# Two-layer graph attention on one core: the last batch's rows, projection and row terms spread over six heads, values of one head at a time, the last batch's end in halves

### What is the reference?

```python
# layer 0 (one head)
h = x @ W
e = leaky_relu((h @ a1)[:, :, None] + (h @ a2)[:, None, :], 0.2)
x = layernorm(x + elu(softmax(where(adj > 0, e, NEG_BIG)) @ h))
# layer 1 (H = 8 heads of 16 features)
x_proj = einsum('bnd,hdf->bhnf', x, W)
e_src = einsum('bhnf,hf->bhn', x_proj, a_src)
e_dst = einsum('bhnf,hf->bhn', x_proj, a_dst)
e = leaky_relu(e_src[..., :, None] + e_dst[..., None, :], 0.2)
e = e + softplus(beta) * log(adj + 1e-6)
h = softmax(where(adj > 0, e, lowest)) @ x_proj
x = layernorm(x + h @ W_out.T)          # x: (8, 1024, 128)
```

### Which lines change?

Four things change. The work for the last batch of layer 0 gets PSUM banks that the heads don't use (`XT` and the third bank of `OUT`); its layer norm statistics come one head earlier, its copy of the transposed rows after the seventh head's comparisons, its row terms in heads 6 and 7, its tables in batch 1; VectorE and no longer ScalarE copies its projection to `xp`, and ScalarE takes five more comparisons of batch 0. GpSimd makes the values of one head at a time in four buffers, started by the mask two heads earlier. The last `combine` is done for seven heads and then for one. The residual goes into PSUM ahead of the last transposition, and copy, product, layer norm and store of the last batch go in two halves.

```diff
-AC0 = (5, 6, 4, 5, 4, 5, 4, 4)
+AC0 = (5, 6, 5, 5, 5, 5, 5, 6)
-T_FINISH, T_X1T, T_PROJ = 2, 3, 4
+T_FINISH, T_X1T, T_PROJ, T_ES = 2, 3, 4, 6
-        V = [sb(f"V{q}", [P, NT, 2, VW, 3]) for q in range(2)]
+        V = [sb(f"V{q}", [P, NT, VW, 3]) for q in range(4)]
+        def es_ps_t(b):
+            return HH[:, 2, 0:P] if is_last(b) else XT[:, 512:512 + P]
+        def proj_banks(b):
+            if is_last(b):
+                return [XT[:, 0:512], XT[:, 512:1024], OUT[:, 2, :]]
+            return [HH[:, k, :] for k in range(3)]
...
-            def values(b, g):
+            def values(b, h):
...
-                if not (isinstance(b, int) and m < 2):
-                    pool.wait_ge(hd_ps, n - 2)
-                if not (isinstance(b, int) and m < 1):
-                    pool.wait_ge(ccmp_v, n - 1)
-                v = V[g % 2]
+                if not (isinstance(b, int) and n < 4):
+                    pool.wait_ge(hd_ps, n - 3)
+                if not (isinstance(b, int) and n < 2):
+                    pool.wait_ge(hm_ok, n - 1)
+                v = V[h % 4]
...
 # ScalarE, batch 0 and 1 of layer 1
-                        if h == T_X1T + 1:
+                        if h == T_X1T + 2:
                             normalise(BS - 1, 1)
-                        if h == T_X1T + 2:
+                        if h == H - 1:
                             copy_x1T(BS - 1)
                             act.dma_start(x1_t[BS - 1], x1b[:]).then_inc(x1_st, 16)
-                        if h == T_PROJ + 2:
-                            copy_proj(BS - 1)
+                    if isinstance(b, int) and b == 1:
+                        if h == 2:
                             copy_es(BS - 1)
                             act.wait_ge(es_ok, BS)
                             act.dma_start(es_dram[BS - 1], es_row[:]).then_inc(es_st, 16)
-                    if isinstance(b, int) and b == 1 and h == 2:
-                        tables(BS - 1)
+                        if h == 3:
+                            act.wait_ge(x1_st, 16 * BS)
+                        if h == 4:
+                            tables(BS - 1)
...
 # VectorE, batch 0
-                        if h == T_FINISH:
+                        if h == T_FINISH - 1:
                             finish(BS - 1, 1, BS // 2 - 1)
-                        if h == T_PROJ + 1:
-                            proj(BS - 1, False)
-                        if h == T_PROJ + 2:
+                        if h == T_ES:
+                            proj(BS - 1)
+                        if h == T_ES + 1:
                             table_max(BS - 1)
-                        if h == H - 1:
+                        if h == H:
                             tables(BS - 1)
 # VectorE, the end
             parts(BS - 1, H - 2)
+            dve.wait_ge(hT_ps, BS - 1)
+            combine_last(0, H - 1)
             parts(BS - 1, H - 1)
-            combine(BS - 1)
-            finish1(BS - 1)
-            normalise1(BS - 1)
+            combine_last(H - 1, H)
+            dve.wait_ge(y_st, 16 * (BS - 1))
+            finish_last(0)
+            finish_last(1)
+            normalise_last(0)
+            normalise_last(1)
...
 # TensorE
-                if h % 2 == 0:
-                    pe.wait_ge(V_ok, b * (H // 2) + h // 2 + 1)
+                pe.wait_ge(V_ok, n + 1)
...
                         if h == T_PROJ:
-                            pe.wait_ge(red_ok, T_PROJ)
                             proj(BS - 1, BS)
-                            pe.wait_ge(xp_ok, BS)
+                        if h == T_ES:
                             transpose_es(BS - 1)
+                        if h == T_ES + 1:
                             spread_m8(BS - 1)
+                            pe.wait_ge(es_ok, BS)
...
-            transposes(BS - 1)
-            out_proj(BS - 1)
+            y1 = [OPb[t // 4][:, (t % 4) * D:(t % 4 + 1) * D] for t in range(NT)]
+            pe.wait_ge(xres_ld, BS * 16)
+            pe.wait_ge(y_ok, BS - 1)
+            for k in range(2):
+                mm(OPb[k], ident[:], xres[:, 4 * k:4 * k + 4, :], start=True, stop=False)
+            pe.wait_ge(last_hc, 2)
+            for t in range(NT):
+                last = nc.tensor.transpose(XT[:, t * P:(t + 1) * P], hc[:, t, :], ident[:])
+                if t % 4 == 3:
+                    last.then_inc(last_hT, 1)
+            for t in range(NT):
+                if t % 4 == 0:
+                    pe.wait_ge(last_cp, t // 4 + 1)
+                last = mm(y1[t], hT[:, t * P:(t + 1) * P], WoT[:], start=False, stop=t % 4 == 3)
+                if t % 4 == 3:
+                    last.then_inc(last_op, 1)
```

More of the change, by code:

```diff
@@ L177, in gnn_kernel, with M8, proj_thirds @@
         cs0_ps = HH[:, 2, 260:388]
-        cs1_ps = HH[0:1, 2, 300:428]
-        es_ps_t = XT[:, 512:512 + P]
-        M8 = XT[:, P:P + H]
+        def es_ps_t(b):
+            return HH[:, 2, 0:P] if is_last(b) else XT[:, 512:512 + P]
+        def M8(b):
+            return OUT[:, 2, 440:440 + H] if is_last(b) else XT[:, P:P + H]
+        def proj_banks(b):
+            if is_last(b):
+                return [XT[:, 0:512], XT[:, 512:1024], OUT[:, 2, :]]
+            return [HH[:, k, :] for k in range(3)]
+        def proj_thirds(b, w):
+            if not is_last(b):
+                return third(HH, w)
+            return [(XT[:].rearrange("p (k n) -> p k n", k=2)[:, :, 0:3 * w].rearrange("p k (t w) -> p k t w", w=w), 0, 6),
+                    (OUT[:, 2, 0:2 * w].rearrange("p (t w) -> p t w", w=w), 6, 8)]
         acc = [OUT[:, 0:2, :], HH[:, 0:2, :]]
@@ L232, in gnn_kernel @@
             ("hc_ok", "hT_ps", "hT_ok", "op_ps", "y_ok", "y_st", "xres_ld")]
+        last_hc, last_hT, last_cp, last_op, last_y, last_lnk = [sem(n) for n in
+            ("last_hc", "last_hT", "last_cp", "last_op", "last_y", "last_lnk")]
         k_lnk, t_lnk, mv1_ok, pt_lnk = [sem(n) for n in ("k_lnk", "t_lnk", "mv1_ok", "pt_lnk")]
@@ L431, in _ @@
             vl = Links(pool, v_lnk, 2)
-            def values(b, g):
[L436 to L439, removed]
+            def values(b, h):
+                n = b * H + h
+                vl.begin(n)
+                if h == 0:
                     pool.wait_ge(xp_ok, b + 1)
                     pool.wait_ge(bexp_ok, b + 1)
-                if not (isinstance(b, int) and m < 2):
-                    pool.wait_ge(hd_ps, n - 2)
-                if not (isinstance(b, int) and m < 1):
-                    pool.wait_ge(ccmp_v, n - 1)
-                v = V[g % 2]
[L447 to L454, removed]
+                if not (isinstance(b, int) and n < 4):
[3 more added lines that the diff above has]
+                v = V[h % 4]
+                vl.link(pool.tensor_tensor(v[:, :, :, 0].rearrange("p t (k f) -> p t k f", k=2),
+                                           xp[:, :, bass.ds(n, 1), :].to_broadcast([P, NT, 2, KW]),
+                                           BD[:, :, bass.ds(n, 1), :].rearrange("p t o k -> p t (o k)").unsqueeze(3)
+                                           .to_broadcast([P, NT, 2, KW]), ALU.mult))
+                hi = v[:].bitcast(BF16).rearrange("p t f (k u) -> p (t f) k u", u=2)[:, :, :, 1]
+                w = v[:].rearrange("p t f k -> p (t f) k")
                 vl.link(pool.tensor_tensor(w[:, :, 1], w[:, :, 0], hi[:, :, 0], ALU.subtract))
@@ L459, in l1_batch @@
             def l1_batch(b):
-                for g in range(H // 2):
-                    values(b, g)
+                for h in range(H):
+                    values(b, h)
                     if is_first(b):
-                        if g == T_FINISH // 2:
+                        if h == T_FINISH:
                             rsqrt_shift(BS - 1)
-                    elif g == H // 2 - 1:
+                    elif h == H - 1:
                         rsqrt(b - 1)
@@ L469, in _ @@
                 l1_batch(b)
-            rsqrt(BS - 1)
+            for g in range(2):
+                pt.begin(BS - 1 + g)
+                pool.wait_ge(mv1_ok, BS + g)
+                pt.link(pool.tensor_tensor(rstd_e[:, 4 * g:4 * g + 4], mv[:, 4 * g:4 * g + 4, 1],
+                                           lneps[:, 4 * g:4 * g + 4], ALU.add))
+                pool.tensor_tensor(rstd[:, 4 * g:4 * g + 4], rstd_e[:, 4 * g:4 * g + 4],
+                                   mhalf[:, 4 * g:4 * g + 4], ALU.pow).then_inc(rs1_ok, 1)
+                pt.end()
         @block.scalar
@@ L530, in copy_x1T @@
                 a.activation(xT[:], XT[:], ACT.Copy, accum_out=csx1[:]).then_inc(x1T_ok, 1)
[L532 to L539, removed]
             def copy_es(b):
@@ L544, in copy_es @@
                     act.wait_ge(es_st, b * 16)
-                a.activation(es_row[:], es_ps_t[0:NT * H], ACT.Copy).then_inc(es_ok, 1)
+                a.activation(es_row[:], es_ps_t(b)[0:NT * H], ACT.Copy).then_inc(es_ok, 1)
             def normalise(b, q):
@@ L680, in _ @@
             l1_batch(0)
```

(89 more changed lines are left out.)

### What did one profiled run look like?

How to read it: one execution, slowest core, us unless ns; L and a number is a source line. 1 busy time by engine, 2 the same in 40 slices (tenths; PEclk the granted TensorE clock), 3 DMA queues, 4 the chain that set the end, 5 groups by cost and what they waited for, 6 DMA issues and landing times.

```text
span 704.2 us, 24734 instructions
## 1 busy us (share of the span) xinstructions
PE 583.9 (83%) x10612; PEld 558.8 (79%) x10612; DVE 610.2 (87%) x1017; ACT 561.0 (80%) x648; POOL 245.2 (35%) x204
## 2 busy tenths in 40 slices
PE   3768798998898877497897987997997987997963
PEld 3468798898887777397897987997997987997962
DVE  2975788898995699869999999899999999899862
ACT  3856976697683698599999998998998997999600
POOL 5000310220222206146442671742652671655401
PEclk9889999999997999899999998998999998999996
DMA  6700023113206121323242242242252242241021
GB/s 218 219 1 1 13 78 93 47 45 91 62 2 185 33 94 48 107 96 94 92 150 71 90 143 88 85 150 69 88 155 83 76 152 93 86 132 62 3 61 30
DMA packets 57058, 61.35 MB, mean 87 GB/s; under 512 B 5760, under 2 KB 47744, under 8 KB 56960
## 3 DMA queue, kind: packets, MB, share of 16 engines
q1 hardware_dynamic: 39200, 50.90, 22.9%
q10 hardware_dynamic: 17760, 8.95, 4.7%
HBM read 50.66 MB, written 8.65 MB: 84 GB/s over the span
## 4 chain that ended last, share of the span: by engine, by line
DVE 32%; PE 12%; issue 10%; ACT 7%; DVEq 1%; POOLq 0%; ACTq 0%; POOL 0%
DVE Hm L948 11%; DVE C L938 10%; ACT C L572 7%; DVE Sb L977 6%; PE HH L1250 4%; DVE yout L1010 2%; PE HH L1252 2%; PE OUT L1250 1%; DVE Sb L988 1%; DVE Sb L989 1%; PE OUT L1252 1%; DVE stats L803 1%; PE XT L1259 1%; PE HH L1248 1%; PE HH L1269 1%
## 5 line engine op out<-in xcount | busy, mean ns | idle before, releaser
L572 ACT ACTIVATE C<-srow,cmpq 128x1024 uint8<-128x1024 f32 x363 | 378.9, 1138 | 0.7 <-ACT es_row L545 0.7
L948 DVE SCALAR_TENSOR_TENSOR Hm<-C,Gt 128x2048 int32<-128x2048 int32 x64 | 158.3, 2473 | 16.6 <-PE HH L1252 7.7
L1250 PE MATMUL HH<-V,Hm 128*128 128x102 bf16 x2048 | 146.5, 216 | 0.0
L448 POOL TENSOR_TENSOR V<-xp,BD 128x272 f32 (+1 forms) x64 | 77.2, 1227 | 193.6 <-PE HH L1252 174.7
L1250 PE MATMUL OUT<-V,Hm 128*128 128x102 bf16 x2048 | 137.6, 209 | 0.0
L1115 PE MATMUL OUT<-hA,Pt 128*128 128x129 f32 x1024 | 129.5, 283 | 6.8 <-DVE hp L822 6.8
L938 DVE TENSOR_SCALAR C<-srow,cmpq 128x1024 uint8<-128x1024 f32 x149 | 132.5, 935 | 0.1
L1115 PEld LDWEIGHTS OUT<-hA,Pt 128*128 128x128 f32 x1024 | 124.7, 198 | 8.7 <-issue 6.4
L1250 PEld LDWEIGHTS HH<-V,Hm 128*128 128x128 fp8e4 x2048 | 115.7, 100 | 0.0
L1250 PEld LDWEIGHTS OUT<-V,Hm 128*128 128x128 fp8e4 x2048 | 108.4, 97 | 0.2
L1252 PE MATMUL HH<-V,GtN 128*128 128x51 bf16 x2048 | 96.9, 188 | 0.0
(11 more groups left out here) (156 smaller groups left out, 732.1 us busy)
## 6 DMA issues: line engine op xcount, KB each, us to landing
srow<-es_scratch SPq DMA_DIRECT2D x64, 512.0 KB, 3.8
xin<-in_x_dram SPq DMA_DIRECT2D x8, 512.0 KB, 6.4
Pt<-in_adj_dram SPq DMA_DIRECT2D x8, 512.0 KB, 6.1
xres<-in_x_dram SPq DMA_DIRECT2D x8, 512.0 KB, 5.5
xres<-x_scratch ACTq DMA_DIRECT2D x8, 512.0 KB, 6.7
out_dram<-yout ACTq DMA_DIRECT2D x8, 512.0 KB, 3.6
x_scratch<-x1b SPq DMA_DIRECT2D x7, 512.0 KB, 3.8
cmpq<-cmps SPq DMA_DIRECT2D x16, 32.0 KB, 3.4
```

The source lines that it names most:

```text
L448: last = pool.tensor_tensor(v[:, :, e, :, 0].rearrange("p t (k f) -> p t k f", k=2), xp[:, :, bass.ds(n + e, 1), :].to_broadcast([P, NT, 2 ...
L572: last = a.activation(C[h % NC][:, c, :], srow[h % 4][:], ACT.Sigmoid, scale=STEEP, bias=cmpq[h // 4][:, h % 4, 0, c:c + 1])
L948: v.scalar_tensor_tensor(Hm[h % 2][:].rearrange("p t n -> p (t n)").bitcast(I32), C[h % NC][:].rearrange("p t n -> p (t n)").bitcast(I32), ...
L1250: mm(o, Hm[h % 2][:, c, t * P:(t + 1) * P], hi[:, c, :], start=False, stop=False)
```

### What were the times without the change?

| what | value |
|---|---|
| median of 3 runs | 704.29 us (702.32 to 705.43) |
| the profiled execution | 705.98 us; its span in the profile 704.2 us |
| busy: DVE, PE, ACT, POOL | 610.2, 583.9, 561.0, 245.2 us |
| load of the residual `xres`, issue to landing, median of 8 | 6.7 us |
| chain that ended last: DVE, PE, issue, ACT | 32%, 12%, 10%, 7% of the span |
| DVE busy in 300 to 345 us and 525 to 570 us | 39.22 and 44.73 of 45 us |

### What was predicted before the run?

VectorE was taken to set layer 1's pace, ScalarE nearly as full, except in batch 0 and at the end. 704 less 4 (batch 0), 6 (end) and 3 (values) gave 691 us, range 681 to 701 us.

### Did it help?

The edit saved 1.4% of the run time.

The changed kernel takes 694.44 us (median of 4 runs, 692.93 to 696.60) against 704.86 us for the kernel before (4 runs, 702.32 to 707.14): ratio 0.9855, 95% interval 0.9821 to 0.9889, 10.4 us less. The profiled execution took 693.91 us, its span is 692.1 us.

The account below looks back on a forecast made before the run.

Parts of the forecast that it names:

- The end: Last batch of layer 1: shorter waits for combined heads (about 3 us), product (about 2) and GpSimd (about 1), 6 us gained.
- The expected limit: At the end: VectorE's 7.6 us wait shrinks about 2 us, less than the residual product's length, since the residual's load lands late.
- The values: GpSimd starting one head's values at a mask's end: collisions grow or shrink about 1 us a batch; 3 us gained overall.
- The strongest rival: Each head's values always meet comparisons: 0.3 us more a head over 64 heads, 19 us, near 713 us; slower 0.09.
- Batch 0: Layer 1: new order removes VectorE's 5.5 us and ScalarE's 6.9 us waits, gives part back; 4 us gained.

### Why was the prediction right, and which step of it failed?

The forecast was 691 us (681 to 701), as 704 us less 4 us for batch 0, 6 us for the end and 3 us for the values; 694.44 us was measured, 10.4 us under before. That the sum was near is luck: one term with the wrong sign (batch 0, 7.4 us off) was made up for in good part by two that were too small (the values by 3.8 us, the end by 1.4 us). Each part put into the kernel alone gave: the end 7.4 us less, the values 6.8 us less, the spread of the last batch's work 3.4 us more. Together that is 10.8 us, each part known to about 2 or 3 us, so the parts add up. The main cause of the gain is thus two parts of nearly the same size, the end of the last batch and the time at which GpSimd makes its values; the spread took 3.4 of their 14.2 us away again.

**The end: right, a little small.** The forecast took 3 us from TensorE's wait for the combined heads, 2 us from VectorE's wait for the product and 1 us from the `pow`. Measured from the start of the last head's sum to the start of the statistics: 13.1 us before (680.36 to 693.46) and 7.9 us after (676.11 to 684.03), 5.2 us less; from there to the end of the normalise step 7.1 and 5.3 us; from there to the end 3.7 and 2.7 us. The expected limit was there: the residual's load landed 2.5 us after TensorE had become free.

**The values: right in kind, half in size.** The forecast saw that GpSimd's work and VectorE's lengthen each other and that the start after a mask would shift the collisions, and counted 3 us; 6.8 us were measured. It took the smaller pieces and the start as one thing. They are not: single heads started by a product took 703.8 us against 705.35 us before, no gain clear of noise; the old pairs started by a mask took 691.87 us, 13.5 us less. So the start alone makes the gain: that kernel differs from the one before in a single wait. With single heads, which make every head start anew, only half of it was seen; since the mask that starts them is another one too, it isn't shown that the split by itself costs the rest. Of 48 masks in the six batches behind batch 0, 16 took longer than 2.3 us before, 24 with single heads after a product, and 6 each with single heads and with pairs after a mask. The comparisons took 0.93 us in the mean before and 0.94 us with single heads after a mask, but 0.82 us with pairs after a mask. Over the six batches the pairs after a mask took 4.9 us off the masks and 11.9 us off the comparisons, put 8.0 us on the `combine`, whose inputs lie in SBUF, and VectorE stood still 0.9 us less. The Trainium skill, "SBUF — State Buffer", section "Who interferes with whom", says that a VectorE instruction with two SBUF inputs contends with a GpSimd instruction that reads SBUF, and that `tensor_reduce` on this chip never does. The traces agree: beside the mask, which has two inputs in SBUF, a subtraction took 3.08 us, and beside statistics from PSUM 1.14 us; the sum, a `tensor_reduce`, took 1.00 us beside GpSimd's products and 0.99 us without them. The subtraction that started at 492.09 us, beside a mask that ended at 494.15 us, ended 1.02 us behind that mask, near the 1.14 us that it takes undisturbed, as if it had stood until the mask was done. Since the sum reads PSUM here, no run shows whether it is the operation or its source that spares it.

**The strongest rival** was that each head's values would always meet comparisons, for 19 us. In part that happens: three comparisons beside them took 2.90 us against 2.06 us alone, and the mean comparison didn't shrink (0.93 to 0.94 us). But only five heads of eight have comparisons right behind the sum, and the masks that came free weighed more.

**Batch 0 (from layer 1's first mask to the first `combine`): wrong.** The step that failed is "the new order takes both out of that chain ... I count 4 us gained". It took both waits out, 5.5 us for a head and 6.9 us for the row terms, as read; and the cost that the forecast named, TensorE waiting for the copy that ScalarE makes after the seventh head's comparisons, came at 6.3 us, with 5.7 us of VectorE behind it. The stretch took 76.7 us against 76.3 us before, no gain in place of 4 us, although the new values alone make it 2.0 us shorter. What the step left out is the load queue. The broadcasts of the rows of all later batches stand behind one wait for the bounds of all eight batches, and these are the last thing that VectorE writes in the last batch's projection step. The queue's rows in the traces before and after:

```profile
292.49 6.88 SPq L330 DMA_DIRECT2D srow<-es_scratch  x4
```

```profile
298.93 2.23 SPq L345 DMA_DIRECT2D srow<-es_scratch  x4
```

With the projection one head later, the first row of batch 1 is asked for at 298.9 us and not at 292.5 us. ScalarE was done with batch 0 at 290.4 us and stood still until 303.15 us, 12.8 us; VectorE 4.7 us. Batch 1's rows don't need those bounds. With only that wait moved behind batch 1's loads the kernel took 686.37 us, 8.1 us under the median of the kernel after, and batch 0 71.8 us in place of 76.7. So the wait is shown to be what turned the spread into a loss: moved, it gives back 4.9 us of batch 0, more than the 3.5 us that the spread alone had added, and batch 0 is then 2.4 us shorter than with the new values alone (74.2 us). What stays open is the projection's own 5.3 us wait, which that kernel still has: a copy of the rows one or two heads earlier was not tried.

### What carries over to other kernels?

When a piece of work is moved later, look up every semaphore that it raises and who waits for it, the load queues too: one wait that stands for all batches can hold a batch that doesn't need it. Where two engines lengthen each other, choose the start of the unhurried one by what the busy one does next: behind it should come instructions that leave it alone (here sums and statistics from PSUM, not the `combine` from SBUF), and fewer starts of larger pieces can beat many small ones (both started by a mask, pairs took 691.87 us and single heads 698.19 us). Time the parts of a combined change alone; a total close to the forecast may hide a loss.

### What did the runs show of the hardware?

TensorE's clock at the end depended on small things. In the kernel after, TensorE ran at a granted clock of 1.00 (the 2.4 GHz level) to the last head, stood 2.5 us for the residual, and then made the same two residual products at 0.54, near the 1.2 GHz level, in 3.64 us; in the kernel with batch 1's rows early it stood 1.96 us, kept 1.00 and took 1.98 us for them. The two stretches, first of the kernel after, then of the other (busy us and count of each engine, then the granted clock, the DMA share and GB/s):

```profile
677.90:681.60 3.70, 3.64 (x6) 1.47 (x7) 0.41 (x2) 0.00 (x0) 0.00 (x0) 0.54 0.00 0
```

```profile
673.40:675.40 2.00, 2.00 (x6) 0.99 (x7) 0.82 (x4) 0.00 (x0) 0.00 (x0) 1.00 0.00 0
```

That is 1.7 us. It is part of what these two traces differ by in the last batch, and doesn't belong to batch 0. With the new end alone TensorE stood 1.98 us, hardly longer, and took 3.2 us at a granted clock of 0.60. So the length of the wait alone doesn't settle it, and what does stays open. In the kernel before, where TensorE had stood 5.6 us, the transposition and the residual's products ran at 0.50; the transposition took 1.97 us there and 1.13 us in the kernel after, at 0.93, so about 0.8 us of what that trace gained at the end is the clock's.

The same pair shows it among the last batch's heads. In both traces TensorE stands still behind the seventh `combine`, 2.45 us in the kernel after and 2.46 us in the one with batch 1's rows early, with VectorE doing the same ahead of it. In the six microseconds behind that wait the granted clock is 0.72 in the first (TensorE makes 121 products) and 1.00 in the other (154), and only in the first does VectorE then wait 1.0 us for a product. One execution of each kernel was traced, so how often each case comes up isn't shown, nor how much of the 8.1 us between the two medians is the clock's.
